# Score matmuls over 128 array rows instead of 64, with the second half filled with zeros

### Which function is being tuned?

```python
q = q * cos + rotate_half(q) * sin
k = k * cos + rotate_half(k) * sin
scale = DH ** (-0.5)                       # DH = 64
scores = jnp.einsum('bqhd,bkhd->bhqk', q, k) * scale
attn = jax.nn.softmax(scores, axis=-1)
out = jnp.einsum('bhqk,bkhd->bqhd', attn, v)
out = out.reshape(b, l, d)
return out @ Wo
```

### What does the change do?

`qTh` and `kTh` are read over all 128 partitions. Their lower half (partitions 64 to 127) is set to zero once at the start of attention (b); the layer norm's scratch overwrites columns 0 to 1023 of it, so these are set to zero again after each of the two layer norms. The sum over 128 rows equals that over 64. The number of matmuls and their columns are unchanged.

```diff
         self._aob_st = {}
+        self.v(lambda v: v.memset(MED2[64:128, 0:4096], 0.0), inc=True)
         self._pend_epi = None
@@
                 self.transpose8([xs[:, c * 128:(c + 1) * 128] for c in range(8)],
                                 n % 4, dst, "vector")
                 _tt[n] = self.em.tok("tensor")
+            self.w8("vector", self.em.tok("tensor"))
+            self.v(lambda v: v.memset(MED2[64:128, 0:1024], 0.0), inc=True)
             tok_xnT = self.em.tok("vector")
@@
                                 self.t(lambda t, sb=sb, sub=sub, kt=kt, qtc=qtc:
                                        t.matmul(
                                            self.bankf(sb + sub),
-                                           kTh[0:64, kt * 128:(kt + 1) * 128],
-                                           qTh[0:64, qtc * 1024 + sub * 512:
+                                           kTh[:, kt * 128:(kt + 1) * 128],
+                                           qTh[:, qtc * 1024 + sub * 512:
                                                qtc * 1024 + sub * 512 + 512],
                                            start=True, stop=True), inc=(sub == 1))
```

### Where does the old version spend its time?

The page is one execution under the profiler, slowest core; times in us unless marked ns, Lnnn a source line. Parts: engine busy times, 40 slices in busy tenths (PEclk is TensorE's granted clock), DMA queues, the critical chain, the costliest instruction groups (busy, mean ns, idle before and its releaser), DMA issues.

```text
span 6844.4 us, 48066 instructions; the slowest of 8 cores (6817.9 to 6844.4 us)
## 1 busy us (share of the span) xinstructions
PE 3241.3 (47%) x14344; PEld 1437.6 (21%) x14344; DVE 3989.1 (58%) x4316; ACT 1028.3 (15%) x1231; POOL 199.2 (3%) x296
## 2 busy tenths in 40 slices
PE   0133333333333344434343799878998453535353
PEld 0022222222222121212121222222222121212121
DVE  0577777777767457575755543335433548484845
ACT  0311111111111100000001145401543100000000
POOL 0010001010000000000000000000000000000000
PEclk9855555555555577777776855558555576767676
DMA  7011111111111112121211000000000112121213
GB/s 127 15 38 35 37 37 36 35 38 34 35 34 34 40 48 88 48 88 47 88 46 53 19 1 0 7 31 13 1 0 13 31 60 75 60 75 60 76 60 112
DMA packets 278304, 303.92 MB, mean 44 GB/s; under 512 B 98202, under 2 KB 213658, under 8 KB 277794
## 3 DMA queue, kind: packets, MB, share of 16 engines
q1 hardware_dynamic: 258242, 236.33, 11.6%
q0 software_dynamic: 19808, 64.53, 4.0%
HBM read 266.15 MB, written 38.27 MB: 44 GB/s over the span
## 4 chain that ended last, share of the span: by engine, by line
DVE 46%; PE 34%; DMA 7%; issue 6%; ACT 3%; SPq 2%; DVEq 1%; another core or an unknown queue 0%; PEldq 0%; ACTq 0%; POOL 0%; POOLq 0%; PEld 0%
PE PS L1618 7%; PE PS L1633 6%; PE PS L1068 5%; PE PS L1072 5%; DMA bigB<-wuT_scr 3%; PE PS L322 2%; DMA bigA<-wdT_scr 2%; DVE bigA L1187 2%; DVE bigA L1172 2%; DVE bigA L1176 2%; DVE bigA L1189 2%; DVE qcol L1122 2%; PE PS L1737 2%; DVE bigB L816 2%; DVE bigA L1165 1%
## 5 line engine op out<-in xcount | busy, mean ns | idle before, releaser
L1662 ACT ACTIVATE med<-PS 128x1024 bf16<-128x1024 f32 x512 | 524.5, 1024 | 991.3 <-PE PS L1633 766.0
L1087 DVE TENSOR_TENSOR bigC<-PS,bigB 128x512 bf16<-128x512 f32 (+1 forms) x192 | 124.2, 647 | 760.5 <-ACT bigB L1080 757.8
L322 PE MATMUL PS<-c_eye,bigA 128*128 128x128 bf16 (+1 forms) x1120 | 126.9, 290 | 781.8 <-DVE bigA L1203 335.9
L1633 PE MATMUL PS<-med 64*128 64x512 bf16 x1024 | 444.4, 575 | 75.9 <-ACT med L1662 43.5
L1080 ACT ACTIVATE bigB<-PS 128x512 bf16<-128x512 f32 (+1 forms) x192 | 107.9, 562 | 2166.8 <-PE PS L1072 2166.7
L1068 PE MATMUL PS<-bigB,med 128*128 128x512 bf16 (+1 forms) x768 | 287.1, 386 | 202.1 <-DMA bigB<-wuT_scr 202.1
L322 PE MATMUL PS<-c_eye,bigB 128*128 128x128 bf16 (+1 forms) x608 | 59.5, 270 | 593.5 <-DVE bigB L1203 591.0
L1022 PE MATMUL PS<-bigA,bigB 128*128 128x512 bf16 x944 | 269.6, 417 | 118.7 <-DMA bigA<-wdT_scr 86.7
L1068 PE MATMUL PS<-med 128*128 128x512 bf16 x768 | 301.9, 393 | 17.7 <-DVE xres L557 15.7
L1072 PE MATMUL PS<-med 128*128 128x512 bf16 x768 | 301.1, 392 | 0.0
L1072 PE MATMUL PS<-bigB,med 128*128 128x512 bf16 (+1 forms) x768 | 285.7, 384 | 0.0
(11 more groups left out here) (205 smaller groups left out, 6224.8 us busy)
## 6 DMA issues: line engine op xcount, KB each, us to landing
bigA<-wdT_scr SPq DMA_DIRECT2D x236, 256.0 KB, 2.8
bigB<-wdT_scr SPq DMA_DIRECT2D x116, 256.0 KB, 2.8
med<-wgT_scr SPq DMA_DIRECT2D x24, 1024.0 KB, 10.4
med<-wuT_scr SPq DMA_DIRECT2D x24, 1024.0 KB, 11.8
bigB<-wgT_scr SPq DMA_DIRECT2D x16, 1024.0 KB, 5.5
bigB<-wuT_scr SPq DMA_DIRECT2D x16, 1024.0 KB, 8.1
bigC<-wg POOLq DMA_DIRECT2D x44, 256.0 KB, 3.1
bigC<-wu POOLq DMA_DIRECT2D x44, 256.0 KB, 3.1
```

Source lines behind the costliest of these rows:

```text
L322: self.t(lambda t, sap=sap, i=i: t.transpose(self.bankb(bank)[0:prow, i * 128:(i + 1) * 128], sap, self.CST["eye128"][:]), inc=(i == n - 1))
L1633: t.matmul(self.bankf(sb + sub), kTh[0:64, kt * 128:(kt + 1) * 128], qTh[0:64, qtc * 1024 + sub * 512: qtc * 1024 + sub * 512 + 512], star ...
L1662: self.s(lambda s, sb=sb, ptb=ptb: s.activation(out=ptb, in_=self.PS[:, sb * 512:(sb + 2) * 512], func=AF.Exp, scale=0.125), inc=True)
```

### How fast was the old version?

| | |
|---|---|
| time, median of 2 runs (lowest, highest) | 6886.03 us (6844.11, 6927.94) |
| the profiled execution | 6846.02 us |
| its span, slowest core | 6844.4 us |
| spans of the 8 cores | 6817.9 to 6844.4 us |
| granted TensorE clock, mean of each core | 0.648 to 0.650 of full speed |
| PE, DVE, ACT busy | 47%, 58%, 15% of the span |
| score matmuls, L1633 (1024) | 444.4 us busy, 575 ns each |
| value matmuls, L1618 (two groups of 512) | 271.5 and 270.5 us busy, 633 and 631 ns each |
| exponentials, L1662 (512) | 524.5 us busy, 1024 ns each |
| heads' loop of attention (b) | 3899 to 4424 us, 4722 to 5238 us |

### What was expected?

TensorE at half clock was taken as the limit, afterwards ScalarE's exponentials: 558, 96 and 80 us make 734 for 1041, a gain of 307, cut to 275 off 6846. Predicted 6570 us, range 6490 to 6720.

### Faster or slower?

The kernel now needs 3.5% less time.

The changed kernel took 6632.22 us (median of 11 runs, 6620.09 to 6739.46) against 6873.26 us before (median of 10 runs, 6844.11 to 6927.94): a ratio of 0.9654, 95% interval 0.9602 to 0.9706, about 3.5% faster. In many runs, and in the profiled one after, the cores of one die show a lower granted clock, so rows are read from a core whose die ran undisturbed: core 3 of the kernels before and after (6844.4 us and 6620.4 us), core 3 or 5 of the experiments.

A forecast was written before the change was run, and what follows sets the result against it.

The forecast's parts named there:

- the cause: Attention heads' loops: TensorE's clock follows how many array rows are driven; 64-row scores hold it at 0.50, 128 keep it up.
- 128 rows cost no matmul time: Scores: 128 rows at the same number of columns add no matmul time; three VectorE memsets cost under 10 us.
- The strongest case against: Scores: zero rows do not count as activity, clock stays 0.50, time about 6855 us; chance of within 2%: 0.12.
- the two loops: Attention's two groups of eight heads: 525 and 516 us before, 1041 in all, falling to 734 us, a gain of 307.
- the pace: Heads' loops after the change: exponentials set it at 1.09 us a key tile, 558 us for 512 tiles.
- the change of heads: Between heads: some 6 us of transposes and copies at each of 16 heads, 96 us, which does not shrink.
- the wait for the reciprocal: Each of 32 half heads: a wait for the 6.54 us reciprocal, estimated 2 to 3 us, 80 us in all.
- a falling clock: Heads' loops: waits may let the clock fall again now and then, so the gain of 307 was cut to 275 us.

### Why was the prediction right on the cause and put the gain too high by a fifth?

**The cause of the gain is TensorE's clock, and the clock follows the rows that the matmuls drive.** The prediction said that TensorE was busy without a gap at half clock because the scores, some half of its matmuls in the heads' loops, drove 64 of the array's 128 rows, and that zeros in the other 64 would bring the clock up. In the loops the granted clock went from 0.58 and 0.57 to 0.92, in their middle from 0.50 to 1.00 (1.2 to 2.4 GHz), and the loops from 1021.5 to 796.7 us, which is the core's whole gain (6844.4 to 6620.4 us). With the scores left at 128 rows and the value products cut to 64 (which leaves half of the keys out of each sum), the clock fell back to 0.57 and 0.55, the loops to 503 and 512 us, and the time to 6844.74 us. With the scores at 64 rows as before and only the output projection padded to 128, the clock of the first group's projection rose from 0.50 to 0.88 and the stretch between the loops fell from 313.8 to 265.3 us, while the loops stayed at 0.57. So it is not one kind of matmul: scores, value products and projection each kept the clock down when they drove 64 rows. Nor is it the share of the array's cells that hold weights: in the kernel before, eight value products in a row (128 rows by 65 columns, 51% of the cells) brought the clock from 0.50 to 1.00, while 128-row scores in turn with 64-row value products (63% on average) stood at 0.50.

TensorE was busy for 100% of stretches of 20 and 40 us at 0.50, in the middle of the loops with 64-row scores (the line below, core 5 before) and in the 64-row projection (4500 to 4540 us). The Trainium skill, page "TensorE: Matmul & The Clock Gate", Part 1, has the clock set by how busy the engine has been; here that is not enough.

```profile
4000.00:4020.00 20.00, 20.00 (x45) 5.00 (x44) 6.35 (x4) 10.24 (x10) 0.00 (x0) 0.50 0.00 1
```

**128 rows cost no matmul time: right.** At a clock of 1.00 four score matmuls took 1.02 us over 64 rows, at the start of a head in the kernel before (the line below, core 5), and take 1.02 us over 128. The zeros cost one VectorE write of 3.47 us and two of 0.91 us. The strongest case against, that rows of zeros do not count, did not come: both operands are zero in the added rows, and the clock rose.

```profile
4028.44 1.02 PE L1633 MATMUL PS<-med 64*128 64x512 bf16 x4 [2.02 <-DVE med L329]
```

**The gain was put at 307 us and cut to 275; it was 225 us on the core read here.** The sum missed on both sides. Before, the two loops were taken as 1041 us, the length of two windows; from the start of the first exponential to the end of the last they are 1021.5, so 19.5 us were never the loops'. After, they were put at 734 us and took 796.7. The largest mis-sized term is the pace. It was taken from three exponentials in a row, 1.09 us a tile and 558 us for 512 tiles. The first half head of a group, in which no epilogue stands, takes 18.55 us for its 16 tiles (core 3 after, its first and its last exponential):

```profile
3905.24 3.26 ACT L1665 ACTIVATE med<-PS 128x1024 bf16<-128x1024 f32 x3 [181.14 <-PE PS L1636]
...
3922.76 1.03 ACT L1665 ACTIVATE med<-PS 128x1024 bf16<-128x1024 f32 x1 [0.20 <-PE PS L1621]
```

That makes 594 us for 32 half heads. ScalarE waits 0.20 us before every second exponential until a value product has freed its buffer; with a fourth buffer this wait was gone and the loops were 21 us shorter. The turn between the two halves of a head, 1.32 us without an exponential at each of 16 heads (21 us), was left out. On the other side, the change of heads was put at 6 us for 16 heads (96 us); it leaves ScalarE idle for 5.41 us, and only 14 changes lie in the loops (76 us). The rest, 106 us, is the wait for the reciprocal and the stretches in which the clock had fallen, for which the sum had 80 us, for the wait alone. The errors after the change are thus 36, 21, -20 and 26 us, and with the 19.5 before they make the 82 us between 307 and 225; the 32 us that the prediction took off for a falling clock covered a part.

**The waits that do not shrink were seen rightly in kind.** The wait for the 6.54 us reciprocal was put at 2 to 3 us for each half head; behind one, ScalarE stood idle for 2.67 us. Issuing its consumer later brought the loops from 796.7 to 723.1 us, 73.6 us, and the time to 6551.1 us. Before the change this wait was hidden, since at half clock the matmuls ahead of the consumer took longer than the reciprocal: TensorE waited for it only behind each group's last head (10.3 us each). After the change it waited 30 times, 68.4 us in all. That such waits would now and then let the clock fall was right as well: after one of 2.14 us the clock was 0.56 for 3 us with TensorE busy again, after another of 1.76 us it stayed at 1.00, and without them the loops' mean clock rose from 0.92 to 0.98 and 0.95.

That the time lay in the range was in part luck: too much for the change of heads hid 20 us of what the pace and the turns added, and the range was wide enough for the rest. The sum was not exact.

### What carries over to other kernels?

Where TensorE is busy without a gap and the granted clock still stands at 0.50, look at the rows of the matmuls: if the contraction fills only 64, padding it with zeros may double the clock at no matmul time, for the price of writing the zeros once. Check what comes next before counting the whole gain: here a clock twice as fast brought out a reciprocal, a buffer count and the turns between stages that had been hidden. All matmuls that take turns in the stretch have to be looked at together, since one kind at 64 rows, some half of the matmuls, kept the clock of the others down.

### What did the runs show of the hardware that was not expected?

The prediction had left open whether rows that hold nothing but zeros count as driven; they do, the clock reached 1.00 with them, and it rose to 0.88 in the projection, where only one of the two operands was zero there. Filling more of the array's cells did not raise the clock by itself: 128-row scores with 64-row value products (63% of the cells on average) stood at 0.50 like the kernel before (50%), while eight value products in a row, 128 rows by 65 columns (51%), brought it to 1.00 in the kernel before. That a clock gain ends at the next engine was seen plainly in the projection: 48.5 us gained between the loops, while the second group's projection gained 4.2 us, as TensorE's wait for VectorE went from 9.5 to 44.8 us.
